# Attention outputs kept transposed, with the softmax sums inverted apart and spread through memory

### Which function is being tuned?

```python
x = layernorm(x + attn(x) @ w_proj)             # causal; 16 query heads, one shared key and value head
x = layernorm(x + xattn(x, ctx) @ Wproj)        # 16 heads, RMS norm on q and k, keys and values from ctx
x = layernorm(x + clip((x @ sign(W).T) * scale + bias, -100, 100))
# both attentions: softmax(q k^T / 4) v, per head
```

### Which lines change?

The transposes t1 and t2 and the ScalarE copy after t2 are gone. The output of pv stays with channels on partitions, in one tile for each half. Per attention and batch, two DMAs gather the 16 rows of sums into a tile of 128 partitions x 32, VectorE inverts it in one instruction, two DMAs store it to memory, and one DMA loads it back with every row repeated on 16 partitions. Four DMAs move the 64 channel rows of the second half into the places of the sums of the first, and one VectorE multiply of 128 x 512 gives the input of t3. The rows of the two projection weights are reordered on the host to fit. The order of the steps is new on every engine; the low parts of the split operands (qLow, kLow, kXLow, qXLow) are on VectorE before and after.

```diff
 "SP": """
-kXstack:0@5 kXstack:1@5 qXstack:0@5 kXstack:2@5 qXstack:1@5 weights:1@3 qXstack:2@5 mS@3 qSstack:0@2 qSstack:1@2
-qSstack:2@2 weights:0@2 mX@5 loadR@3 loadC@3 store@7 loadX
+denS:1@3 mX@5 loadX rstoreS@3 shiftS@3 weights:0@2 rloadS@3 kXstack:0@4 kXstack:1@4 qXstack:0@4 denX:0@5 kXstack:2@4
+weights:1@2 qXstack:1@4 denX:1@5 qXstack:2@4 mS@2 rstoreX@5 shiftX@5 rloadX@5 loadC@2 loadR@2 qSstack:0@1 qSstack:1@1
+denS:0@2 store@7 qSstack:2@1
 "PE": """
-maxS:0@2 maxS:1@2 maxS:2@2 qkX:0@5 qkX:1@5 qkX:2@5 maxS:3@2 t1S:0@3 qkX:3@5 maxS:4@2 qkX:4@5 t1S:1@3 qkX:5@5 qkX:6@5
-maxS:5@2 qkX:7@5 t2S@3 qkX:8@5 maxS:6@2 maxS:7@2 qkX:9@5 maxS:8@2 qkX:10@5 qkX:11@5 pvX:0@5 qkX:12@5 x2T@6 maxS:9@2
-qkX:13@5 qkX:14@5 qkX:15@5 maxS:10@2 qX@4 t3S@3 ffn@6 qS mS@2 pvX:1@5 kv:0@3 t1X:0@5 t1X:1@5 kv:1@3 maxX:0@4 qkS:0@2
-maxX:1@4 qkS:1@2 qkS:2@2 maxX:2@4 t2X@5 maxX:3@4 maxX:4@4 qkS:3@2 qkS:4@2 maxX:5@4 maxX:6@4 qkS:5@2 maxX:7@4 qkS:6@2
-t3X@5 qkS:7@2 qkS:8@2 maxX:8@4 maxX:9@4 maxX:10@4 qkS:9@2 qkS:10@2 maxX:11@4 qkS:11@2 maxX:12@4 pvS:0@2 x1T@3
-maxX:13@4 maxX:14@4 maxX:15@4 q@3 mX@4 kvS kX@3 vT@1 pvS:1@2
+x2T@6 pvX:1@5 mS@2 ffn@6 kv:0@3 qS kv:1@3 maxX:0@4 qkS:0@2 maxX:1@4 qkS:1@2 maxX:2@4 qkS:2@2 maxX:3@4 qkS:3@2 maxX:4@4
+maxX:5@4 qkS:4@2 qkS:5@2 maxX:6@4 qkS:6@2 maxX:7@4 qkS:7@2 qkS:8@2 maxX:8@4 maxX:9@4 qkS:9@2 qkS:10@2 maxX:10@4
+qkS:11@2 maxX:11@4 pvS:0@2 maxX:12@4 maxX:13@4 t3X@5 maxX:14@4 maxX:15@4 pvS:1@2 x1T@3 mX@4 vT@1 q@3 maxS:0@1 maxS:1@1
+maxS:2@1 qkX:0@4 maxS:3@1 qkX:1@4 qkX:2@4 maxS:4@1 maxS:5@1 qkX:3@4 qkX:4@4 kvS qkX:5@4 maxS:6@1 qkX:6@4 maxS:7@1
+qkX:7@4 maxS:8@1 qkX:8@4 qkX:9@4 kX@3 qkX:10@4 maxS:9@1 qkX:11@4 qkX:12@4 pvX:0@4 qkX:13@4 qkX:14@4 qkX:15@4 maxS:10@1
+qX@3 t3S@2
...
+            def take_sums(tag):
+                def emit(b, half):
+                    if b >= 1:
+                        sp.wait_ge(signal["rden" + tag], done(b - 1, "rden" + tag))
+                    sp.wait_ge(signal["ot" + tag], done(b, "ot" + tag, half + 1))
+                    sp.dma_start(den[tag][64 * half:64 * (half + 1), :], ot[tag][half][HD:P:32, :])\
+                        .then_inc(signal[f"den{tag}{half}"], 16)
+            def shift(tag):
+                def emit(b, k):
+                    sp.wait_ge(signal[f"den{tag}0"], done(b, f"den{tag}0"))
+                    sp.wait_ge(signal["ot" + tag], done(b, "ot" + tag))
+                    for j in range(4):
+                        sp.dma_start(ot[tag][0][32 * j + HD:32 * (j + 1), :], ot[tag][1][32 * j:32 * j + HD, :])\
+                            .then_inc(signal["shift" + tag], 16)
+            def store_sums(tag):
+                def emit(b, k):
+                    if b >= 1:
+                        sp.wait_ge(signal["rload" + tag], done(b - 1, "rload" + tag))
+                    sp.wait_ge(signal["rden" + tag], done(b, "rden" + tag))
+                    for half in range(2):
+                        sp.dma_start(sums[tag].rearrange("(j g) n -> g j n", g=2)[half, :, :],
+                                     rden[tag][64 * half:64 * (half + 1), :]).then_inc(signal["rstore" + tag], 16)
+            def load_sums(tag):
+                def emit(b, k):
+                    sp.wait_ge(signal["rstore" + tag], done(b, "rstore" + tag))
+                    if b >= 1:
+                        sp.wait_ge(signal["on" + tag], done(b - 1, "on" + tag))
+                    sp.dma_start(rall[tag][:, :], sums[tag].unsqueeze(1).to_broadcast([8, HD, DC * T]))\
+                        .then_inc(signal["rload" + tag], 16)
...
-                    source = Use("t2" + tag, 0, b)
-                    pe.wait_ge(source.drained, source.n + 1)
+                    pe.wait_ge(signal["on" + tag], done(b, "on" + tag))
                     project_tokens("t3" + tag, 0, b, onT[tag], weights, {0: 0, 1: D})
...
+            def invert(tag):
+                def emit(b, k):
+                    for half in range(2):
+                        dve.wait_ge(signal[f"den{tag}{half}"], done(b, f"den{tag}{half}"))
+                    if b >= 1:
+                        dve.wait_ge(signal["rstore" + tag], done(b - 1, "rstore" + tag))
+                    dve.reciprocal(rden[tag][:, :], den[tag][:, :]).then_inc(signal["rden" + tag], 1)
             def normalise(tag):
...
+                    dve.wait_ge(signal["rload" + tag], done(b, "rload" + tag))
+                    dve.wait_ge(signal["shift" + tag], done(b, "shift" + tag))
...
+                    dve.tensor_tensor(onT[tag][:, :, :].rearrange("p c t -> p (c t)"), ot[tag][0][:, :],
+                                      rall[tag][:, :], ALU.mult).then_inc(signal["on" + tag], 1)
```

More of the change, by code:

```diff
@@ L58 @@
+maxX:5@4 qkS:4@2 qkS:5@2 maxX:6@4 qkS:6@2 maxX:7@4 qkS:7@2 qkS:8@2 maxX:8@4 maxX:9@4 qkS:9@2 qkS:10@2 maxX:10@4
[3 more added lines that the diff above has]
+qX@3 t3S@2
 """,
     "ACT": """
-kX@4 kvT@1 otS:1@3 vS@2 expX:0@5 expX:1@5 expX:2@5 expX:3@5 expX:4@5 expX:5@5 expX:6@5 expX:7@5 expX:8@5 expX:9@5
@@ L61 @@
-expX:10@5 kHigh@1 expX:11@5 t2S@3 expX:12@5 x2T@6 otX:0@5 kXMid@4 qX@4 expX:13@5 expX:14@5 expX:15@5 qXMid@4 mS@2
-otX:1@5 qS kv:0@3 kv:1@3 expS:0@2 expS:1@2 expS:2@2 t2X@5 expS:3@2 expS:4@2 expS:5@2 kSq@3 expS:6@2 expS:7@2 expS:8@2
-x1T@3 expS:9@2 kMid@1 expS:10@2 expS:11@2 otS:0@2 mX@4 q@3 qMid qSq@3
+otX:0@5 expX:13@5 expX:14@5 qX@4 expX:15@5 qXMid@4 qMid@1 x2T@6 otX:1@5 mS@2 kv:0@3 qS kv:1@3 expS:0@2 expS:1@2
+expS:2@2 expS:3@2 expS:4@2 expS:5@2 expS:6@2 expS:7@2 expS:8@2 expS:9@2 expS:10@2 kSq@3 expS:11@2 otS:0@2 otS:1@2
@@ L64 @@
+x1T@3 mX@4 kMid@1 q@3 vS@1 qSq@3 expX:0@4 expX:1@4 expX:2@4 expX:3@4 expX:4@4 kvT expX:5@4 expX:6@4 expX:7@4 expX:8@4
+expX:9@4 kX@3 expX:10@4 expX:11@4 expX:12@4 kXMid@3 kHigh
 """,
     "DVE": """
-ln3@7 qN@4 maxS:7@2 maxS:8@2 maxS:9@2 kXLow@4 maxS:10@2 setGamma@3 qXRest@4 sum1@3 fBias@6 qXLow@4 fClip@6 qLow@1
-fSum@6 mS@2 stats1@3 qRest kRest@1 t1X:0@5 aggr1@3 setFfn@2 t1X:1@5 stats3@6 aggr3@6 maxX:0@4 maxX:1@4 maxX:2@4
-maxX:3@4 maxX:4@4 maxX:5@4 maxX:6@4 kSum@3 maxX:7@4 sum2@5 maxX:8@4 ln1@3 maxX:9@4 maxX:10@4 maxX:11@4 maxX:12@4
@@ L69 @@
-maxX:13@4 maxX:14@4 maxX:15@4 kN@3 mX@4 stats2@5 kLow@1 qSum@3 kXRest@3 maxS:0@1 maxS:1@1 maxS:2@1 maxS:3@1 t1S:0@2
-aggr2@5 maxS:4@1 t1S:1@2 maxS:5@1 maxS:6@1 ln2@5
+maxX:5@5 maxX:6@5 maxX:7@5 maxX:8@5 maxX:9@5 onX@6 maxX:10@5 maxX:11@5 maxX:12@5 maxX:13@5 sum2@6 ln1@4 maxX:14@5
+maxX:15@5 kSum@4 mX@5 kLow@2 setGamma@4 rdenS@3 maxS:0@2 maxS:1@2 maxS:2@2 qSum@4 maxS:3@2 maxS:4@2 maxS:5@2 kN@4
+stats2@6 setFfn@3 maxS:6@2 aggr2@6 stats3@7 maxS:7@2 maxS:8@2 kXRest@4 onS@3 maxS:9@2 qN@4 ln2@6 maxS:10@2 qXRest@4
@@ L71 @@
+kXLow@4 qXLow@4 kRest@1 sum1@3 aggr3@7 mS@2 qLow@1 stats1@3 aggr1@3 ln3@7 fBias@6 fClip@6 rdenX@5 fSum@6 qRest
+maxX:0@4 maxX:1@4 maxX:2@4 maxX:3@4 maxX:4@4
 """,
     "POOL": """
-rstd1@1 mask:0 mask:1 mask:2 rsK@1 mask:3 mask:4 mask:5 rsQ@1 rstd2@3 vX:0@1 vX:1@1 rstd3@3
+rstd3@5 rstd1@1 mask:0 mask:1 mask:2 mask:3 mask:4 mask:5 rsK@1 rsQ@1 rstd2@3 vX:0@1 vX:1@1
 """,
@@ L79 @@
 RING_OF = {}
-BANKED = ("qS", "kvS", "vT", "maxS", "mS", "t1S", "t2S", "t3S", "kv", "kX", "x1T", "q", "qX",
-          "maxX", "mX", "t1X", "t2X", "t3X", "x2T", "ffn")
+BANKED = ("qS", "kvS", "vT", "maxS", "mS", "t3S", "kv", "kX", "x1T", "q", "qX",
+          "maxX", "mX", "t3X", "x2T", "ffn")
 def turn_of(engine):
@@ L117 @@
     "scoresX": CROSS_CHUNKS, "expX": CROSS_CHUNKS, "pvX": 2, "otX": 2,
-    "rdenS": 2, "rdenX": 2,
+    "denS0": 16, "denS1": 16, "shiftS": 64, "rdenS": 1, "rstoreS": 32, "rloadS": 16, "onS": 1,
+    "denX0": 16, "denX1": 16, "shiftX": 64, "rdenX": 1, "rstoreX": 32, "rloadX": 16, "onX": 1,
     "k_sq": 1, "k_ss": 1, "k_ms": 1, "k_rs": 1, "k_norm": 1, "v_placed": 2,
@@ L131, in decoder_program @@
 def decoder_program(nc, xT_d, x_d, ctxT_d, w_q, w_kv, w_proj, wq, wkv, wproj, q_gamma, k_gamma, ffn_wT, ffn_scale,
-                    ffn_bias, out):
+                    ffn_bias, out, sums):
     es = ExitStack()
@@ L211, in decoder_program @@
         vaX = sb("vaX", [P, TT, H, 2 * HD])
-        ot = {n: sb("ot" + n, [P, 4, T]) for n in "SX"}
-        rden = {n: sb("rden" + n, [P, TT, H]) for n in "SX"}
-        on = {n: sb("on" + n, [P, TT, D]) for n in "SX"}
+        ot = {n: [sb(f"ot{n}{half}", [P, DC * T]) for half in range(2)] for n in "SX"}
+        den = {n: sb("den" + n, [P, 32]) for n in "SX"}
+        rden = {n: sb("rden" + n, [P, 32]) for n in "SX"}
+        rall = {n: sb("rall" + n, [P, DC * T]) for n in "SX"}
         onT = {n: sb("onT" + n, [P, DC, T]) for n in "SX"}
@@ L343, in max_rows @@
                 return emit
+            def take_sums(tag):
[5 more added lines that the diff above has]
+                        .then_inc(signal[f"den{tag}{half}"], 16)
+                return emit
+            def shift(tag):
[5 more added lines that the diff above has]
+                            .then_inc(signal["shift" + tag], 16)
+                return emit
+            def store_sums(tag):
[6 more added lines that the diff above has]
```

(46 more changed lines are left out.)

### What does the profiler show before the change?

How to read it: one execution, slowest core, us unless ns; L and a number is a source line. 1 busy time by engine, 2 the same in 40 slices (tenths; PEclk the granted TensorE clock), 3 DMA queues, 4 the chain that set the end, 5 groups by cost and what they waited for, 6 DMA issues and landing times. The chain is left out here.

```text
span 721.5 us, 15836 instructions
## 1 busy us (share of the span) xinstructions
PE 654.3 (91%) x5488; PEld 447.3 (62%) x5488; DVE 547.3 (76%) x1160; ACT 428.9 (59%) x849; POOL 331.3 (46%) x306
## 2 busy tenths in 40 slices
PE   5788899999999999999999999999999999977683
PEld 4354566676767576676767675767766666634341
DVE  2463886979798888989797988889888978674623
ACT  2326476757667485757577675857576757644140
POOL 3207481817373553728082735537282818362001
PEclk9698999999999999999999999999999999997675
DMA  4323233332413233242424132322423231303000
GB/s 138 97 66 99 78 91 90 89 90 52 135 51 94 74 91 86 75 119 75 119 56 137 46 104 68 91 81 80 115 75 105 75 104 31 104 2 103 16 1 29
DMA packets 64511, 58.31 MB, mean 81 GB/s; under 512 B 9136, under 2 KB 64176, under 8 KB 64432
## 3 DMA queue, kind: packets, MB, share of 16 engines
q1 hardware_dynamic: 64432, 57.31, 28.2%
HBM read 14.81 MB, written 4.19 MB: 26 GB/s over the span
## 5 line engine op out<-in xcount | busy, mean ns | idle before, releaser
L854 DVE TENSOR_REDUCE peakX<-work 128x2 f32<-128x512 f32 x256 | 158.7, 681 | 6.3 <-PE work L446 5.0
L719 ACT ACTIVATE ptX<-score 128x512 f32<-128x512 f32 x256 | 135.7, 608 | 33.7 <-PE score L488 32.7
L842 DVE TENSOR_REDUCE peakS<-work 128x2 f32<-128x512 f32 (+3 forms) x176 | 105.6, 635 | 25.7 <-PE work L432 25.6
L711 ACT ACTIVATE ptS<-score 128x512 f32<-128x512 f32 x192 | 105.0, 619 | 7.0 <-PE score L471 6.9
L1077 POOL TENSOR_SCALAR_AFFINE_SELECT ptS<-ptS 128x512 f32<-128x512 f32 (+1 forms) x96 | 87.1, 920 | 35.3 <-ACT ptS L711 34.1
L446 PE MATMUL work<-kaX,qaX 96*128 96x256 bf16 x512 | 89.5, 278 | 9.1 <-DVE peakX L854 4.2
L488 PE MATMUL score<-qaX,kaX 98*128 98x256 bf16 x512 | 86.0, 283 | 7.4 <-DMA qaX<-negX 6.5
L1099 POOL COPY vaX<-kvraw 128x256 f32<-128x256 f32 x32 | 12.9, 431 | 172.8 <-PE out_bank L528 172.8
L1091 POOL TENSOR_TENSOR q_rsq<-q_msq,halfpow 128x32 f32<-128x32 f32 x16 | 87.0, 5436 | 2.6 <-POOL q_msq L1086 0.4
L1091 POOL TENSOR_TENSOR k_rsq<-k_msq,halfpow 128x32 f32<-128x32 f32 x16 | 86.9, 5433 | 2.3
L446 PEld LDWEIGHTS work<-kaX,qaX 96*128 96x128 bf16 x512 | 43.7, 99 | 56.9 <-DVE peakX L854 21.1
(11 more groups left out here) (115 smaller groups left out, 1218.6 us busy)
## 6 DMA issues: line engine op xcount, KB each, us to landing
qaS<-partS SPq DMA_DIRECT2D x96, 128.0 KB, 2.4
kaX<-k_parts SPq DMA_DIRECT2D x96, 128.0 KB, 2.4
qaX<-q_parts SPq DMA_DIRECT2D x96, 128.0 KB, 2.4
xT<-in_xT SPq DMA_DIRECT2D x16, 256.0 KB, 3.1
ctxT<-in_ctxT SPq DMA_DIRECT2D x16, 256.0 KB, 3.1
x_res<-in_x SPq DMA_DIRECT2D x16, 256.0 KB, 3.1
out<-x SPq DMA_DIRECT2D x16, 256.0 KB, 2.2
wkvx<-in_wkv SPq DMA_DIRECT2D x1, 512.0 KB, 5.6
```

Source lines behind the costliest of these rows:

```text
L711: act.activation(dst, score_of(b, "S", c)[:, :], ACT.Exp, scale=SCALE)\
L719: act.activation(ptX[:, kt, h:h + 2, :].rearrange("p h q -> p (h q)"), score_of(b, "X", c)[:, :], ACT.Exp, scale=SCALE).then_inc(signal["e ...
L842: dve.tensor_reduce(peak["S"][:, 0:HC * BLOCKS].rearrange("p (x i) -> p i x", i=BLOCKS)[:, i, x:x + n], w[:, 0:n * keys].rearrange("p (j k ...
L854: dve.tensor_reduce(top[:, t, h:h + 2], w[:, :].rearrange("p (h k) -> p h k", h=2), AX.X, ALU.max).then_inc(w.drained, 1)
```

### How long did it take before?

| | |
|---|---|
| median of 3 runs | 726.37 us (725.48 to 727.67) |
| profiled execution, its own time | 723.18 us |
| its span | 721.5 us |
| TensorE matmul busy | 654.3 us (91%) |
| VectorE busy | 547.3 us (76%) |
| ScalarE busy | 428.9 us (59%) |
| GpSimd busy | 331.3 us (46%) |
| DMA queue of the loads and stores, share of 16 engines | 28.2% |

### Faster or slower?

Run time went up by 1.1%.

The changed kernel takes 732.5 us (median of 6 runs, 730.14 to 739.48) against 725.05 us before on the same chip: a ratio of 1.0106, 95% interval 1.006 to 1.0151. It is slower by about 1%; the forecast was 697 us. Its profiled execution took 732.1 us, with a span of 730.4 us.

A forecast was written before the change was run, and what follows sets the result against it. TensorE was taken to bound the steady part; 726 us less 48 for removed work, plus 13 taken back and 6 for the ends, gave 697 us, 8 times in 10 between 678 and 720; slower had 0.13.

The forecast's parts named there:

- the right limit: Steady part: TensorE bounds it, busy 156.27 of 160 us, against VectorE 137.18 and ScalarE 107.22.
- 48 less 13: All 16 batches: 48 us saved on TensorE, less 13 us because TensorE waits more often for VectorE's maxima.
- 6 us for the ends: Pipeline's end and start: the bare DMA chain costs about 4 us longer per attention, perhaps 6 us in all.
- three DMAs of 2.4 us: Chain from output and sums to multiply: three DMAs of about 2.4 us each replace four short on-chip steps.
- The removed work: TensorE, each batch: 24 f32 transposes at 0.125 us, 3.0 us per batch, 48 us over 16 batches.
- The new order: Steady part: the step order gives the DMA chain slack; no cost of its own was counted.
- SyncE's load: SyncE queue: 18 added DMAs per batch at 0.63 us, up to 11 us more issue, with room in steady part.
- The strongest way to slower: SyncE's in-order waits delay stacking DMAs; TensorE waits 3 to 4 us more per batch than saved; about 738 us.

### Why was the prediction wrong?

The prediction named the right limit, took the gain too large, and mis-sized most of all what the memory trip gives back. In steps from the old kernel to the changed one, by medians: taking out the transposes, copies and division, -26.2 us (725.25 to 699.04); the new order, +8.6 (707.62); the DMAs and the inversion as load, +3.6 (711.23); waiting for the sums to come back through memory, +21.3 (732.5). The main cause of the slower kernel is this wait, and it is paid at the ends: with the wait kept for batches 3 to 12 and dropped for the first three and last three, the kernel took 715.1 us, 16 to 17 us less than the changed kernel. The forecast had 35 us of net gain (48 less 13), nothing for the order, nothing for the load and 6 us for the ends, so it missed by about 9, 9, 4 and 15 us.

**The wait at the ends: the step that failed.** The prediction allowed about 4 us more for each attention at the end and "perhaps 6 us in all" with the start, less than its own two attentions at 4 us. For the last batch, the time from the copy of the output to the projection went from 4.16 to 12.24 us. The forecast counted three DMAs of 2.4 us. In the trace of the last batch the gather of the sums takes 1.8 us and their store 2.35 us from issue to landing, as assumed. But between the store and the load SyncE issues the four DMAs that shift the second half's rows (2.48 us): the store has landed at 703.06 us and the load goes out at 704.51, 1.45 us later. And the load of 256 KB takes far more than 2.4 us. The chain that ended last in the changed kernel has it as one piece (start, us, what):

```profile
704.51 4.29 DMA rallX<-sums_X
```

And the start lost more than one chain: against the kernel that issued the trip but did not wait for it, 3.8 us by batch 0 and 9.6 us by batch 3. In batch 0 the multiply of the self attention waited 1.63 us for the sums and that of the cross attention 1.01 us, and the projection behind the first ran at half the clock (3.64 us, against 1.97 in the kernel that waited in the middle only); how the rest of the 9.6 us came about is open. The drain lost 1.6 us in the last turns and 9.3 us after. Of the 9.3, 7.7 are the longer way from the copy to the projection (12.24 against 4.5 us), and 1.0 is that the eight matmuls of the projection, after 10.39 us without work, ran at a granted clock of 0.50 throughout: 3.8 us against 2.8 where part of them ran at 1.00. From 560 us to the end the granted clock was 0.78 of full speed on average, 0.86 before the change and 0.82 in the kernel that issued the trip without waiting.

The Trainium skill, "DMA: Bandwidth & Descriptors", section "Anatomy of one DMA — SWDGE (gpsimd) path", puts about 2 us on every DMA whatever its size, most of it the confirmation that the data has landed, for transfers issued on GpSimd's path. The transfers here, issued by SyncE, agree in kind: 2.0 us for 32 KB and 2.4 us for 128 KB. The same page of the Trainium skill, section "Rules for kernel authors", advises to issue early, compute, and wait late. The full pipeline of this kernel does that, and there the wait costs next to nothing (1.4 us in eight batches); at the ends there is nothing left to compute meanwhile.

**The removed work: right in kind, too large.** TensorE does bound the full pipeline and its work was on the path: without the transposes, in the old order and without DMAs, a batch takes 37.57 us instead of 39.57. But 24 transposes were priced at 3.0 us per batch, from 1.04 us for eight in a row, and gave 2.0 us with everything that went with them. Of the 48 us the prediction took back 13, because a busier VectorE would make TensorE wait for the maxima. About a third of the 3.0 us was indeed missing, but not for that reason: VectorE was busy 88% there, TensorE 98.5%, and TensorE waited for VectorE only 0.3 us in 160.

**The new order: priced at nothing.** The prediction treated the order as the slack that hides the trip. It has a price without any trip: the same kernel without transposes and DMAs took 699.0 us in the old order and 707.6 us in the new one, 0.56 us per batch in the full pipeline. TensorE then waits for the normalised q (2.6 us in 160 us), for the last maxima and for the values of the self attention, and the changed kernel shows the same waits. Whether the old order could have carried the trip more cheaply was not tried: in the kernel before, the cross projection stands some 8 us behind the last copy (364.07 against 356.02 us), less than the 12 us that the trip took in the last batch.

**SyncE's load: right in kind.** The prediction gave 18 more issues of about 0.6 us per batch and room for them, at no cost. With all of them issued and none waited for, the kernel took 711.2 us against 707.6 without any: 3.6 us, little beside 11 us of issue per batch.

**The strongest way to slower** was that SyncE's in-order waits hold back the operands of other steps in every batch, for 738 us. The time came out near it, by another way: the full pipeline gained (39.57 to 38.24 us per batch), and the ends lost.

### What carries over to other kernels?

In a software pipeline of 16 batches, price a longer chain apart for the full pipeline and for its ends: here the same 8 us of latency cost 0.2 us per batch in the middle and 16 to 17 us at the ends, close to two thirds of what the removed work gave. Add up a chain that goes through DMAs with the issues that stand in line ahead of each transfer, and take the load's own time, not that of the nearest DMA. When a change comes with a new order of steps, ask what the order costs without the change.

### What was not expected of the hardware?

Here a matmul's time in a row of its like overstated what removing it gave: eight f32 transposes took 1.04 us together, 0.13 us each, but taking out 24 of them, with their copies and waits, saved 2.0 us per batch, 0.083 us each. A load of 256 KB that repeats eight rows of memory on sixteen partitions each took 4.29 us from the start of its issue to the step that waited for it, in a stretch where TensorE was idle; over all batches these loads landed in 3.5 to 4.5 us. The three loads of the same size from the inputs landed in 3.1 us (median) before the change, and in the changed kernel in 2.9, 3.9 and 4.3 us, the two slower ones issued right behind a load of the sums. In the trace the semaphore of each load of the sums rises by a first step soon after the issue and by eight when the data lands (708.15 to 708.80 us in the last batch), those of the input loads by sixteen. Whether a load of the sums laid out otherwise would land sooner was not tried.
